# Other instruction orders, attention values by groups, and a clip on GpSimd in a one-layer decoder on eight cores

### Which function is being tuned?

```python
# x, ctx: (4, 256, 256); 16 heads of 16; latent width 64
k_eff = (Wq.T @ Wuk).reshape(nh, hs, nl);  v_eff = (Wuv.T @ Wo.T) by heads
c_kv = x @ Wdkv.T;  q = (x @ Wq.T) by heads
attn = softmax(causal(q @ k_eff @ c_kv.T / 4));  y = (attn @ c_kv) @ v_eff
x = layernorm(x + y)
s = 448 / max|x|;  t = 448 / max|ctx|          # maxima over whole tensors
x = layernorm(x + fp8(x * s) @ fp8(ctx * t) / (s * t) + bias)
# ternary weights, groups of 64 numbers, bf16:
scale = clip(mean(|w|), 1e-8);  w = clip(round(w / scale), -1, 1) * scale
h = silu(x @ w_gate) * (x @ w_up)
x = layernorm(x + rms_norm(h) @ w_proj)
```

### Which lines change?

It replaces the four order lists. In PE_ORDER, V:0 and q:1 of the second batch entry now stand ahead of the first block sums wS:0; in ACT_ORDER veff, ckv:1 and k:1 stand ahead of wA:0; in DVE_ORDER max:5 stands ahead of the reductions of ctx (cmax), and cq stands earlier. PV is one step for each head group instead of each pair. The last pair of the last batch entry is copied, transposed, normalised and summed up as two parts of one group. The lower bound 1e-8 of the ternary scales is taken by GpSimd. The ends of the last batch entry are a step of their own (end:3). The fillers change in number.

```diff
@@ -53,35 +53,39 @@
 V_GROUPS = ((0, 1), (0, 0), (1, 1), (1, 0))
 T1_RING, T0_RING = 4, 4
 
+PARTS_OF_Y = tuple((2 * pair, 2 * pair + 2) for pair in range(2 * B - 1)) + ((4 * B - 2, 4 * B - 1), (4 * B - 1, 4 * B))
+FIRST_LAST_PART = 2 * B - 2
+LAST_PARTS = len(PARTS_OF_Y) - FIRST_LAST_PART
+
 WAVES = {"SS": "SS", "W": "ST", "TT": "TT"}
 
 
 PE_ORDER = """
-keT:0@5 ckv:0@3 q:0:0@6 keT:1@5 k:0:0@2 k:0:1 q:0:1 SS:0:1@4,0 ckv:1@6 SS:2:3@2,4 SS:4:5@0,6 k:1:0@3 k:1:1 veff@5 wS:0:0@4
-M:0@2 wS:0:1@1 wS:0:2@3 wS:0:3@0 q:1:0@2 M:1@6 q:1:1 V:0@6 V:1@7 W:6:0@2,4 W:7:1@6,0 W:8:2@2,4 W:9:3@0,6 W:10:4@2,4
-W:11:5@6,0 ckv:2@4 PV:0@5 PV:1@1 wS:1:0@2 M:2@6 YT:0@5 wS:1:1@7 q:2:0@3 wS:1:2@6 YT:1@1 wS:1:3@0 q:2:1 k:2:0@5 k:2:1 q:3:0@4
-M:3@6 q:3:1 W:12:6@6,2 W:13:7@4,0 W:14:8@2,6 W:15:9@4,0 W:16:10@6,2 PV:2@0 ckv:3@1 W:17:11@4,6 k:3:0@0 k:3:1 wS:2:0@2 M:4@3
-PV:3@7 YT:2@3 wS:2:1@6 ctxmax@4 wS:2:2@5 M:5@0 YT:3@2 xoT@3 wS:2:3@6 V:2@7 W:18:12@4,0 W:19:13@2,6 W:20:14@4,0 W:21:15@6,2
-W:22:16@4,0 PV:4@3 M:6@2 W:23:17@6,0 V:3@3 M:7@0 TT:18:19@6,4 PV:5@2 TT:20:21@6,0 YT:4@4 YT:5@5 TT:22:23@6,2 PV:6@0 YT:6@1
-PV:7@6 YT:7@1
+ckv:0@2 keT:0@7 keT:1@3 k:0:0@0 q:0:0@4 q:0:1 k:0:1 SS:0:1@6,2 veff@4 ckv:1@0 SS:2:3@4,6 k:1:0@3 k:1:1 SS:4:5@4,0 M:0@3
+q:1:0@6 q:1:1 V:0@4 wS:0:0@3 wS:0:1@7 M:1@0 wS:0:2@3 V:1@5 wS:0:3@3 W:6:0@0,6 W:7:1@2,4 W:8:2@0,6 ckv:2@2 W:9:3@4,0 V:2@2
+k:2:0@3 k:2:1 W:10:4@0,6 ckv:3@4 wS:1:0@2 q:2:0@5 wS:1:1@7 M:2@6 wS:1:2@4 q:2:1 wS:1:3@7 k:3:0@2 V:3@4 k:3:1 W:11:5@6,0
+PV:0@3 PV:1 M:3@5 W:12:6@6,0 PV:2@5 PV:3 W:13:7@2,0 W:14:8@4,6 YT:0@1 q:3:0@2 ctxmax@3 q:3:1 YT:1@6 W:15:9@0,4 W:16:10@6,2
+PV:4@5 PV:5 wS:2:0@4 wS:2:1@1 M:4@0 W:17:11@6,2 wS:2:2@4 YT:2@5 PV:6@1 M:5@7 wS:2:3@0 PV:7 W:18:12@6,4 W:19:13@0,2
+W:20:14@6,4 W:21:15@2,0 YT:3@4 PV:8@5 PV:9 M:6@6 W:22:16@2,0 W:23:17@6,4 PV:10@3 M:7@4 PV:11 TT:18:19@4,0 YT:4@2 YT:5@3
+TT:20:21@4,6 TT:22:23@0,2 PV:12@4 PV:13 xoT@5 YT:6@4 PV:14@0 YT:7@3 PV:15@2 YT:8@7
 """.split()
 
 ACT_ORDER = """
-keT:0 ckv:0 keT:1 k:0 q:0 ckv:1 wA:0 k:1 neg:0 veff wS:0:0 wS:0:1 neg:1 wS:0:2 q:1 wS:0:3 V:0 V:1 exp:0 exp:1 exp:2 exp:3
-exp:4 exp:5 wA:1 yT:0 ckv:2 yT:1 neg:2 wS:1:0 wS:1:1 wS:1:2 wS:1:3 q:2 k:2 neg:3 q:3 exp:6 exp:7 own exp:8 exp:9 wA:2 yT:2
-ckv:3 exp:10 exp:11 k:3 neg:4 wS:2:0 yT:3 wS:2:1 neg:5 wS:2:2 wS:2:3 xoT V:2 exp:12 exp:13 dist:0 exp:14 exp:15 exp:16 yT:4
-neg:6 exp:17 V:3 neg:7 cq exp:18 exp:19 yT:5 exp:20 exp:21 dist:1 exp:22 yT:6 exp:23 whole dist:2 yT:7
+keT:0 ckv:0 keT:1 k:0 q:0 veff ckv:1 k:1 wA:0 neg:0 q:1 wS:0:0 wS:0:1 neg:1 wS:0:2 V:0 wS:0:3 V:1 exp:0 exp:1 exp:2 ckv:2
+exp:3 V:2 wA:1 exp:4 ckv:3 wS:1:0 wS:1:1 wS:1:2 neg:2 wS:1:3 k:2 q:2 exp:5 k:3 neg:3 yT:0 exp:6 V:3 yT:1 exp:7 exp:8 wA:2 q:3
+exp:9 cq exp:10 wS:2:0 neg:4 yT:2 wS:2:1 exp:11 wS:2:2 neg:5 wS:2:3 yT:3 exp:12 exp:13 dist:0 exp:14 exp:15 neg:6 yT:4 own
+exp:16 exp:17 neg:7 yT:5 exp:18 dist:1 exp:19 exp:20 exp:21 exp:22 yT:6 xoT exp:23 yT:7 yT:8 dist:2 whole
 """.split()
 
 DVE_ORDER = """
-q:0 k:0:1 max:0 max:1 max:2 max:3 max:4 cmax:0 max:5 cmax:1 cmax:2 cmax:3 cspread wB:0 max:6 max:7 max:8 max:9 wT:0 max:10
-max:11 wO:0 wU:0 norm:0 wC:0 norm:1 wB:1 wT:1 sta:0 max:12 max:13 max:14 wO:1 max:15 max:16 wU:1 wC:1 max:17 own norm:2
-ctxmax norm:3 wB:2 max:18 max:19 max:20 far:0 nrm:0 max:21 wO:2 max:22 max:23 wT:2 wU:2 wC:2 cq sta:1 norm:4 norm:5 far:1
-nrm:1 sta:2 norm:6 gs:6 norm:7 gs:7 sta:3 far:2 nrm:2 nrm:3
+q:0 k:0:1 max:0 max:1 max:2 max:3 max:4 max:5 cmax:0 cmax:1 max:6 max:7 max:8 cmax:2 wB:0 wT:0 wO:0 max:9 wU:0 wC:0 cmax:3
+wB:1 cspread max:10 max:11 wT:1 wO:1 max:12 wU:1 max:13 max:14 norm:0 ctxmax norm:1 wC:1 max:15 max:16 sta:0 max:17 norm:2 cq
+max:18 max:19 wB:2 max:20 max:21 wO:2 norm:3 far:0 max:22 max:23 sta:1 own nrm:0 wT:2 norm:4 norm:5 wU:2 far:1 nrm:1 wC:2
+sta:2 norm:6 gs:6 norm:7 gs:7 norm:8 gs:8 sta:3 end:3 far:2 nrm:2 nrm:3
 """.split()
 
 POOL_ORDER = """
-res:0 rs:0 wD:0 res:1 wD:1 wD:2 rs:1 xoT res:2 rs:2 rs:3
+wB:0 wD:0 wB:1 res:0 rs:0 wB:2 res:1 wD:1 rs:1 res:2 wD:2 xoT rs:2 rs:3
 """.split()
 
 SP_ORDER = """
...
 ACT_STEPS, DVE_STEPS, POOL_STEPS, SP_STEPS = ([split_word(word)[0] for word in order] for order in (ACT_ORDER, DVE_ORDER, POOL_ORDER, SP_ORDER))
+
+
+def part_of(group):
+    return next(i for i, (first, end) in enumerate(PARTS_OF_Y) if first <= group < end)
...
@@ -130,12 +141,12 @@
 HIDDEN = ((0, 4), (4, 6), (6, 8))
 
 HIDDEN_ACT = (("silu", 0), ("silu", 1), ("hi", 0), ("silu", 2), ("hi", 1), ("mid", 0), ("sq", 2), ("mid", 1))
-HIDDEN_DVE = (("h", 0), ("h", 1), ("rest", 0), ("h", 2), ("rest", 1), ("sum", 0), ("sum", 1), ("lo", 1))
+HIDDEN_DVE = (("h", 0), ("h", 1), ("rest", 0), ("sum", 0), ("h", 2), ("rest", 1), ("sum", 1), ("lo", 1))
 HIDDEN_POOL = (("sq", 0), ("sq", 1), ("lo", 0))
 
-HIDDEN_PE = (("hi", 0), ("hi", 1), ("mid", 0), ("whole", 2), ("mid", 1), ("sum", 0), ("sum", 1), ("sq", 2), ("lo", 1), ("lo", 0))
+HIDDEN_PE = (("hi", 0), ("hi", 1), ("mid", 0), ("whole", 2), ("sum", 0), ("sum", 1), ("sq", 2), ("mid", 1), ("lo", 1), ("lo", 0))
 LATE_WEIGHTS = 1
-START_FILL, END_FILL, TAIL_FILL = 12, 11, (8, 6)
+START_FILL, END_FILL, TAIL_FILL = 11, 15, (10, 8)
 
...
+        def of_part(n):
+
+            first, end = PARTS_OF_Y[n]
+            if end - first == 2:
+                return slice(0, 2 * T)
+            ip = V_GROUPS[first % GROUPS][1]
+            return slice(ip * T, (ip + 1) * T)
+
+        def channels_of_part(n):
+            first, end = PARTS_OF_Y[n]
+            m = first % GROUPS // 2
+            if end - first == 2:
+                return slice(2 * m, 2 * m + 2)
+            ip = V_GROUPS[first % GROUPS][1]
+            return slice(2 * m + ip, 2 * m + ip + 1)
+
         tok = lambda b: slice(b * T, (b + 1) * T)
         row_of = lambda a, row: a[:, row // QB, :, row % QB, :]
         by_group = lambda a: a.rearrange("p t (g j) -> p g t j", g=GROUPS)
@@ -479,11 +506,14 @@
                     pool.wait_ge(wdelta_done, n + 1)
                     nc.gpsimd.dma_start(w_sb[:, n], w_delta[:], accum_op=ALU.add).then_inc(wtern_done[n], 16)
                 elif kind == "res":
-                    pool.wait_ge(y_done, 2 * (n + 1))
+                    pool.wait_ge(y_done, part_of(GROUPS * n + GROUPS - 1) + 1)
                     pool.wait_ge(ld["x"], 16 * B)
                     nc.gpsimd.tensor_tensor(y_sb[:, n], y_sb[:, n], by_group(x_sb[:, QB * n:QB * (n + 1)]), ALU.add).then_inc(resid_done, 1)
                 elif kind == "rs":
                     rsqrt_of(QB * n, QB)
+                elif kind == "wB":
+                    pool.wait_ge(wraw_done, W_SUMS * (n + 1))
+                    nc.gpsimd.tensor_scalar(w_scale[:], w_scale[:], 1e-8, None, ALU.max).then_inc(wclip_done, 1)
                 elif kind == "xoT":
                     pool.wait_ge(own_done, 1)
                     pool.wait_ge(ld["bias"], 16)
@@ -573,10 +603,12 @@
                     act.wait_ge(T_full, 2 * n + 2)
                     nc.scalar.activation(dst, src, ACT.Exp, scale=SCALE).then_inc(exp_done, 1)
                 elif kind == "yT":
-                    act.wait_ge(PV_full, 8 * n + 8)
-                    if n >= 2:
-                        act.wait_ge(YT_full, n - 1)
-                    copy_out(yT_sb[:, n % 2], bank(USES[("PV", n)][0]), yT_done)
+                    first, end = PARTS_OF_Y[n]
+                    pair, cols = first // 2, of_part(n)
+                    act.wait_ge(PV_full, 4 * end)
+                    if pair >= 2:
+                        act.wait_ge(YT_full, part_of(2 * pair - 3) + 1)
+                    copy_out(yT_sb[:, pair % 2, cols], bank(USES[("PV", n)][0])[:, cols], yT_done)
                 elif kind == "dist":
                     act.wait_ge(neg_mean_done, n + 1)
                     if n:
...
@@ -714,28 +746,30 @@
                         to = neg_max[:, b, 0, 8 * ip:8 * ip + 8]
                         nc.vector.tensor_reduce(to, src.rearrange("p (g t) -> p g t", t=P), AX_X, ALU.max, negate=True).then_inc(max_done, 1)
                 elif kind == "norm":
-                    b, pair = divmod(n, 2)
+                    first, end = PARTS_OF_Y[n]
+                    b, groups = first // GROUPS, end - first
                     dve.wait_ge(YT_full, n + 1)
-                    y = bank(USES[("YT", n)][0]).rearrange("p (h d) -> p h d", d=VW)
-                    nc.vector.reciprocal(rden[:, n % 2], y[:, :, HS]).then_inc(rden_done, 1)
+                    y = bank(USES[("YT", n)][0])[:, 0:groups * T].rearrange("p (h d) -> p h d", d=VW)
+                    of_rden = rden[:, n % 2, 0:groups * QB * 4]
+                    nc.vector.reciprocal(of_rden, y[:, :, HS]).then_inc(rden_done, 1)
                     dve.wait_ge(rden_done, n + 1)
-                    of_pair = y_sb[:, b, 2 * pair:2 * pair + 2]
+                    of_y = y_sb[:, b, channels_of_part(n)]
                     nc.vector.tensor_tensor(
-                        of_pair.rearrange("p g t (h d) -> p (g t h) d", d=HS), y[:, :, 0:HS],
```

(85 more changed lines are left out.)

### What did one profiled run look like?

The page is one execution under the profiler, slowest core; times in us unless marked ns, Lnnn a source line. Parts: engine busy times, 40 slices in busy tenths (PEclk is TensorE's granted clock), DMA queues, the critical chain, the costliest instruction groups (busy, mean ns, idle before and its releaser), DMA issues.

```text
span 120.4 us, 3143 instructions; the slowest of 8 cores (114.8 to 120.4 us)
## 1 busy us (share of the span) xinstructions
PE 104.4 (87%) x1281; PEld 65.9 (55%) x1281; DVE 89.0 (74%) x161; ACT 69.0 (57%) x110; POOL 19.7 (16%) x34
## 2 busy tenths in 40 slices
PE   5999998299999999999999989989986839689930
PEld 1356463176576576657657647655654413279820
DVE  5755578290879969988995997979999977535841
ACT  4024301966666897978989867769789501015500
POOL 5301000001000103050000430000273020104621
PEclk9999999958999999999999999999999995899999
DMA  2743998100499790018000044000450000000001
GB/s 53 164 103 103 183 129 249 46 3 2 112 127 292 208 182 10 5 23 158 5 0 7 4 93 87 0 3 7 82 98 0 0 0 0 0 5 0 3 0 44
DMA packets 5517, 7.80 MB, mean 65 GB/s; under 512 B 544, under 2 KB 4608, under 8 KB 5504
## 3 DMA queue, kind: packets, MB, share of 16 engines
q0 software_dynamic: 896, 3.15, 16.2%
q1 hardware_dynamic: 4176, 4.06, 12.3%
q10 hardware_dynamic: 432, 0.39, 1.2%
HBM read 7.41 MB, written 0.13 MB: 63 GB/s over the span
## 4 chain that ended last, share of the span: by engine, by line
PE 53%; DVE 19%; DMA 16%; issue 5%; ACT 2%; POOL 1%; POOLq 0%; DVEq 0%
PE psum L947 9%; DMA w_sb<-in_w_ffn 8%; DMA xT<-in_xT 8%; PE psum L1056 6%; PE psum L1011 6%; PE psum L951 5%; PE psum L930 5%; PE psum L1111 5%; PE psum L901 2%; PE psum L1071 2%; PE psum L1004 2%; PE psum L996 2%; PE psum L1019 2%; PE psum L1065 2%; DVE stats L656 2%
## 5 line engine op out<-in xcount | busy, mean ns | idle before, releaser
L574 ACT ACTIVATE probs<-psum 128x1024 f32<-128x1024 f32 x24 | 24.3, 1022 | 9.7 <-PE psum L962 6.3
L712 DVE TENSOR_REDUCE neg_max<-psum 128x4 f32<-128x1024 f32 x16 | 19.3, 1219 | 3.1 <-PE psum L947 3.0
L962 PE MATMUL psum<-kq 32*128 32x256 f32 x128 | 16.1, 402 | 0.0
L947 PE MATMUL psum<-kq 32*128 32x256 f32 x128 | 16.1, 400 | 0.0
L901 PE MATMUL psum<-group_b 128*128 128x512 bf16 x37 | 12.7, 509 | 1.5 <-DVE group_b L682 1.5
L1056 PE MATMUL psum<-probs,v_aug 128*32 128x256 f32 (+1 forms) x256 | 11.9, 328 | 0.0
L715 DVE TENSOR_REDUCE neg_max<-psum 128x8 f32<-128x1024 f32 x8 | 9.7, 1222 | 2.9 <-PE psum L951 2.9
L947 PEld LDWEIGHTS psum<-kq 32*128 32x128 f32 x128 | 9.6, 184 | 3.1 <-issue 2.8
L930 PE MATMUL psum<-mask_b,ident_b 64*64 64x256 bf16 (+2 forms) x96 | 9.9, 280 | 1.1 <-issue 0.6
L939 PE MATMUL psum<-maskT_b,ident_b 64*64 64x128 bf16 (+2 forms) x96 | 10.1, 281 | 0.2 <-ACT probs L574 0.2
L1011 PE MATMUL psum<-xT,wqT 128*128 128x256 f32 x32 | 10.1, 448 | 0.0
(11 more groups left out here) (150 smaller groups left out, 197.1 us busy)
## 6 DMA issues: line engine op xcount, KB each, us to landing
w_sb<-in_w_ffn POOLq DMA_DIRECT2D x3, 512.0 KB, 9.3
w_sb<-w_delta POOLq DMA_DIRECT2D x3, 512.0 KB, 4.6
xT<-in_xT SPq DMA_DIRECT2D x4, 256.0 KB, 5.5
ctx_sb<-in_ctx SPq DMA_DIRECT2D x4, 256.0 KB, 9.4
x_sb<-in_x SPq DMA_DIRECT2D x4, 256.0 KB, 8.8
w_third<-in_w_third SPq DMA_DIRECT2D x1, 320.0 KB, 3.5
wqT<-in_w_query SPq DMA_DIRECT2D x2, 128.0 KB, 5.6
kq<-negT SPq DMA_DIRECT2D x16, 2.0 KB
```

The costliest lines, as they stand in the source:

```text
L574: nc.scalar.activation(dst, src, ACT.Exp, scale=SCALE).then_inc(exp_done, 1)
L712: nc.vector.tensor_reduce(to, src.rearrange("p (j v t) -> p j v t", j=2, v=2), AX_X, ALU.max, negate=True).then_inc(max_done, 1)
L947: ins = nc.tensor.matmul(bank(k + j)[:, T * v:T * (v + 1)], q_sb[rows, v, b, m, P:T], k_sb[rows, v, b, m], start=False, stop=True, skip_gr ...
L962: ins = nc.tensor.matmul(bank(k + j)[:, T * v:T * (v + 1)], k_sb[rows, v, b, m, 0:P], q_sb[rows, v, b, m], start=False, stop=True, skip_gr ...
```

### How long did it take before?

| what | value |
|---|---|
| time, median of 2 runs | 122.67 us (122.19 to 123.14) |
| the profiled execution | 122.25 us, span 120.4 us on core 1 |
| spans of cores 0 to 7 | 117.5, 120.4, 115.7, 120.0, 120.1, 118.6, 118.8, 114.8 us |
| busy on core 1 | PE 104.4 (87%), DVE 89.0 (74%), ACT 69.0 (57%), POOL 19.7 (16%) us |
| granted clock from 24 to 30 us | core 1 0.72, core 7 1.00 |
| first mixed wave starts | core 1 at 29.98 us, core 7 at 24.89 us |
| PE busy on core 1, 40 to 60 and 60 to 80 us | 19.82 and 19.67 us |
| VectorE before max:5 on core 1 | idle 2.77 us until the ctx landing |

### Faster or slower?

The changed kernel took 139.44 us (median of 11 runs, 137.65 to 141.2), the kernel before 122.32 us beside it (median of 10). The ratio is 1.14, with a 95% interval of 1.1336 to 1.1464: 17 us slower, where 3 us faster had been forecast.

A forecast was written before the change was run, and what follows sets the result against it. The slowest core, set by when the first slice of feed-forward weights lands, was taken to bound the kernel: 122.7 - 3 - 0.3 - 0.5 = 118.9, with 0.3 us allowed for new waits 119.2 us, range 117.4 to 121.6.

The forecast's parts named there:

- the price of the clip: Clip moved from VectorE to GpSimd: frees 4.25 us of VectorE, GpSimd may take longer; counted as 0.3 us gained.
- The named way to a slower time: GpSimd's clip stalls VectorE's in-order queue by 2 us three times, split tail adds 1 us: 125.9 us; slower had chance 0.05.
- The head start: Slowest core's first mixed wave, by the new order: start near 27 instead of 30 us, taken as 3 us gained.
- a clock that holds: Around the first block sums on core 1: TensorE idles little under the new order, so its granted clock should not drop.
- a later start is carried to the end: From the first mixed wave TensorE is busy about 98% until 80 us, so a later start lasts to the end.
- Cores with an early landing: Cores where the first weight slice lands early: they gain less, but were 3 to 5 us ahead.
- The tail: Last pair in two halves: more VectorE operations, shorter last transfer, fillers fit and may hold the clock; 0.5 us gained.

### Why was the prediction wrong?

**The main cause, which was sized at a gain of 0.3 us.** The step that failed is the price of the clip, the maximum with 1e-8 that keeps the weight scales from being zero. The prediction, 119.2 us in all, priced the move of the clip by what VectorE gives up, 4.25 us in three operations, and let GpSimd's own time stand as "may take longer". On GpSimd one clip of 128x2048 bf16 takes 5.40 us, against 0.69 us on VectorE. The experiments ran where the kernel before took 121.21 us, and where the whole change, at 1.14 times that, would take 138.2 us (an estimate). With the clip put back on VectorE and everything else left new, the kernel took 121.43 us. With the old orders and only the clip moved it took 134.95 us. The clip on GpSimd is the whole loss, 14 to 17 us by either order.

**How 16 us of GpSimd time become 17 us of the kernel.** VectorE's list is fixed, so it stands still for a clip in two ways. It waits for the result: 10.40 us at the first, 1.54 us at the second. Or it is shut out: beside a clip, operations with two inputs in SBUF end only 0.6 to 1.2 us before it does, and those with a constant and one such input 0.1 to 0.6 us after it. This is shown by the kernel with the clip on VectorE and, on GpSimd, operations of the same size whose results nobody reads: 137.59 us against 121.43, with VectorE's busy time 14.1 us longer in four operations. Its reductions are not touched (1.22 us from PSUM and 0.68 us from SBUF, beside a clip as elsewhere). The Trainium skill, SBUF — State Buffer, section "Who interferes with whom", says that VectorE and GpSimd share one pair of SBUF ports as an exclusive lock, held for a whole instruction, for VectorE operations in a two-port mode or with two SBUF inputs, and that reductions on this chip never need it. On which operations are stretched the traces agree: 5.01 and 6.70 us against 1.21 and 0.68, and reductions at their usual length. On how long the lock is held they agree only in part, and the measurement decides. Counted back by their usual lengths, the operations with one input got through 0.1 us before the clip's end, but those with two inputs 1.9 us before it, alike on all eight cores: the selection w_on ended at 42.06 us with GpSimd's operation running to 42.70, and c_minus_q, a step of the context's fp8 rounding, at 83.65 with the clip running to 84.84. Recorded starts do not tell who goes first: w_signed, which takes the signs of the weights, lost though its record starts 0.42 us ahead of GpSimd's, and kept its 0.68 us with the old orders, 0.29 us ahead of a clip; why is open. The trace before already held a hint: two clips took 1.80 and 1.76 us on VectorE, the first 0.69. The two ran beside GpSimd's additions (46.98 and 67.87 us, 1.26 us each); the prediction suspected that and did not turn it around to ask what a GpSimd operation four times as long would do.

**The first clip stood behind a landing.** GpSimd also issues the loads of the weights, and issues the third slice only when the second has landed. The prediction had no term for this wait, which stands in the program ahead of GpSimd's list. The first clip could start only at 39.68 us instead of about 28. With that clip alone taken ahead of the wait the kernel took 127.43 us instead of 138.2: its place is worth about 11 us. The remaining 6 us are the operation itself.

**The named way to a slower time had the right mechanism at little more than a third of its size.** It was given as a stall of 2 us, three times, and slower had a chance of 5%. Measured were 10.40, 1.54, and 4.3 us beside the third.

**The head start was real and did not last.** Foreseen were a wave at about 27 instead of 30 us, a clock that holds and 3 us gained at the end, since TensorE is busy from there on. The start (first exponential at 27.93 instead of 31.62 us) and the clock came (1.00 from 24 to 30 us, before 0.72 on the slowest core). The step that failed here is "a later start is carried to the end", turned around: with the clip on VectorE the lead of 3.7 us, slowest core against slowest core, was 1.6 us at the next batch entry and 0.5 us at the last exponential. Up to 52 us TensorE, which had been idle for 0.2 us in its first stretch of waves, was idle for 2.7 us: 1.1 us for the activations of entry 2, 0.4 us behind the second slice of weights and 1.1 us for a shift of the maxima by DMA. An earlier start runs into transfers that came less early; the load of the second slice was issued at 27.80 instead of 29.37 us, 1.6 us of the 3.7. From the first exponential to the last TensorE was idle for 4.1 us, before for 1.7, which is 2.4 of the 3.2 us lost. Cores with an early landing were to gain less; with the clip on VectorE they lost, the quickest taking 116.1 to 116.7 us instead of 114.1 to 115.0, which no step of the prediction foresaw. The kernel as a whole was level with the one before (ratio 1.0015). That the transfers took the lead is read from the traces; no run moved them.

**The tail gave next to nothing.** A gain of 0.5 us was forecast for the split last pair and the fillers. From the last exponential to the spread of the last maximum it was 8.3 us before and 8.1 us with the clip on VectorE, and from there to the end 21.6 and 21.8 us.

### What carries over to other kernels?

Price a moved operation by its time on the engine it goes to, and put that time twice: once as a wait of its reader, and once as a span in which VectorE can run little but reductions. Then ask where in the new engine's fixed order it stands, loads and DMA issues ahead of its list included. Before counting an earlier start as gained, look for the transfers that later steps wait for; if they do not come as much earlier, the lead can be spent there. And read more than the slowest core: an order that helps it can cost the others.

### What did the runs show of the hardware?

- A clip of 128x2048 bf16 in place took 5.40 us on GpSimd and 0.69 us on VectorE, where GpSimd takes 7.8 times as long; reading a constant tile in its place did not make it faster (5.40 to 5.72 us). The Trainium skill, GPSIMD Engine Reference, section "Engine selection", calls one-input elementwise work on GpSimd roughly line-rate; the measurement decides, and here it is not near VectorE's rate for this type.
- GpSimd can be held up too: its addition of 128x512 f32 took 1.26 us in the kernel before and 2.18 and 2.19 us in two of three places after, where VectorE had started an operation with two inputs in SBUF 0.16 us ahead of it (w_delta at 70.63 us, w_on at 103.52).
- A TensorE that is starved by VectorE pays again. In the changed kernel it was idle for 9.34 us behind the first clip, and four projection matmuls at 48.66 us then took 1.97 us, where they took 1.05 us at the full clock; the mean granted clock from 40 to 60 us was 0.74 and had been 1.00. This is inside the 17 us; how much of it is the clock no run shows, and the prediction had no term for it.
